# Fused vision-text block on one core: VectorE's low parts and statistics reordered, the second text loaded in two parts, and the text normalisations exchanged between VectorE and ScalarE

### Which function is being tuned?

```python
h = concatenate([patches @ W_tok, txt], axis=1)      # patches: 8 x 64 x 768
x = layernorm(h)                                     # over the 256 features
for q, k, v:  y = x @ W.T                            # 256 x 256
              y = sigmoid(4 * (batchnorm(y) * gamma + beta - 1))   # over all 1536 tokens
qk = heads(q * k) * 16 ** -0.5                       # 16 heads of 16
out = qk @ (v_h.T @ v_h)                             # per batch and head
h = h + out @ Wp.T + bp
x = layernorm(h)
u = layernorm(gelu(x @ ternary(W_fc).T), ln_w, ln_b) # 1024 hidden
return h + u @ ternary(W_proj).T                     # ternary(W): sign(W) where |W| > mean|W| / 2
```

### What was edited?

The second text is loaded in two halves of two tiles, the second of them behind the fifth patch chunk (`load_embed(4)`). VectorE takes the statistics of the first text, then those of two tiles of the second, then normalises the first text, then takes the statistics of the other two. ScalarE normalises the second text, behind the high parts of the first, and makes its four image copies two ahead of the second text's high parts and two behind them; GpSimd's offsets now belong to the second text. Later, the low parts of pair 3 stand ahead of the statistics of hidden tile 2, those of tile 3 move behind the second `g_lo`, and those of tiles 4 and 5 both stand behind the fourth.

```diff
-STATISTICS_AFTER = (((3,), (4,), (), (5,)), ((6, 7), (8,), (9,), (10,)), ((11,), (), (), ()))
+STATISTICS_AFTER = (((), (3,), (), (4, 5)), ((6, 7), (8,), (9,), (10,)), ((11,), (), (), ()))
...
+            def load_second_text(half):
+                t0 = 2 * GROUP_TILES + 2 * half
+                sp.dma_start(h[:, t0:t0 + 2, :], text_in[1][:, 2 * half:2 * half + 2, :]).then_inc(text_loaded[1 + half], 16)
...
             load_embed(2)
-            load_text(0)
+            load_first_text()
             load_embed(3)
-            load_text(1)
+            load_second_text(0)
             load_embed(4)
+            load_second_text(1)
...
-            act.wait_ge(text_loaded[0], 16)
-            act.wait_ge(text_offset_ready, 1)
-            for i, t in enumerate(tiles_of(first)):
-                act.activation(xn[:, t, :], h[:, t, :], ACT.Identity, bias=text_offset[:, i:i + 1],
-                               scale=norm_rstd[:, 0, t:t + 1]).then_inc(xn_ready[0], 1)
             act.wait_ge(w_v_loaded, 16)
             w_hi(V)
             for k in range(DIM_CHUNKS):
                 xT_hi(k, first)
-            for t in range(IMAGE_TILES):
+            act.wait_ge(text_loaded[1], 16)
+            act.wait_ge(text_loaded[2], 16)
+            act.wait_ge(text_offset_ready, 1)
+            for i, t in enumerate(tiles_of(second)):
+                act.activation(xn[:, t, :], h[:, t, :], ACT.Identity, bias=text_offset[:, i:i + 1],
+                               scale=norm_rstd[:, 0, t:t + 1]).then_inc(xn_ready[1], 1)
+
+            def image_copy(t):
                 bank = full(("embed", t))
                 act.wait_ge(norm_stat, 2 * GROUP_TILES + t + 1)
                 act.activation(h[:, t, :], bank[:, 0:DIM], ACT.Copy).then_inc(embed_ready, 1)
+
+            image_copy(0)
+            image_copy(1)
             for k in range(DIM_CHUNKS):
                 xT_hi(k, second)
+            image_copy(2)
+            image_copy(3)
...
-            ts = slice(GROUP_TILES * first, GROUP_TILES * (first + 1))
-            pool.wait_ge(norm_moment, GROUP_TILES)
+            ts = slice(GROUP_TILES * second, GROUP_TILES * (second + 1))
+            norm_rsqrt(1, first)
+            pool.wait_ge(norm_moment, 2 * GROUP_TILES)
             pool.tensor_scalar(text_minus_mean[:, :], norm_moments[:, 0, ts, 0], -1.0, None, ALU.mult)\
                 .then_inc(text_minus_mean_ready, 1)
-            norm_rsqrt(1, first)
+            norm_rsqrt(2, second)
             pool.wait_ge(text_minus_mean_ready, 1)
-            pool.wait_ge(norm_rstd_ready, 1)
+            pool.wait_ge(norm_rstd_ready, 2)
             pool.tensor_tensor(text_offset[:, :], text_minus_mean[:, :], norm_rstd[:, 0, ts], ALU.mult)\
                 .then_inc(text_offset_ready, 1)
-            norm_rsqrt(2, second)
...
             norm_statistics(0, 0, tiles_of(first))
             dve.wait_ge(text_loaded[1], 16)
-            norm_statistics(0, GROUP_TILES, tiles_of(second))
-            normalise(1, second)
+
+            def first_text_normalised():
+                normalise(0, first)
+                dve.wait_ge(text_loaded[2], 16)
+
+            norm_statistics(0, GROUP_TILES, tiles_of(second), second_half=first_text_normalised)
             w_lo(V)
...
             g_statistics(0, 1)
+            x2_lo(3)
             g_statistics(0, 2)
-            x2_lo(3)
```

More of the change, by code:

```diff
@@ L289, in block @@
         bank_full = [sem(f"bank_full{b}") for b in range(8)]
-        text_loaded = [sem("text_loaded_g1"), sem("text_loaded_g2")]
+        text_loaded = [sem("text_loaded_g1"), sem("text_loaded_g2_a"), sem("text_loaded_g2_b")]
         w_v_loaded, w_kq_loaded = sem("w_v_loaded"), sem("w_kq_loaded")
@@ L385, in load_embed, with load_first_text @@
                 sp.dma_start(embed[:, f, :], embed_in[f]).then_inc(embed_loaded[f], 16)
-            def load_text(n):
-                sp.dma_start(h[:, GROUP_TILES * (n + 1):GROUP_TILES * (n + 2), :], text_in[n])\
-                    .then_inc(text_loaded[n], 16)
+            def load_first_text():
+                sp.dma_start(h[:, GROUP_TILES:2 * GROUP_TILES, :], text_in[0]).then_inc(text_loaded[0], 16)
+            def load_second_text(half):
+                t0 = 2 * GROUP_TILES + 2 * half
+                sp.dma_start(h[:, t0:t0 + 2, :], text_in[1][:, 2 * half:2 * half + 2, :]).then_inc(text_loaded[1 + half], 16)
             load_embed(0)
@@ L1013, in full, with norm_statistics @@
                 return psum[:, BANK[what], :]
-            def norm_statistics(layer, done, tiles, embedded=False, between=None):
+            def norm_statistics(layer, done, tiles, embedded=False, between=None, second_half=None):
                 for t in tiles:
+                    if second_half is not None and t == tiles[2]:
+                        second_half()
                     source = full(("embed", t))[:, 0:DIM] if embedded else h[:, t, :]
```

### What did one profiled run look like?

How to read it: one execution, slowest core, us unless ns; L and a number is a source line. 1 busy time by engine, 2 the same in 40 slices (tenths; PEclk the granted TensorE clock), 3 DMA queues, 4 the chain that set the end, 5 groups by cost and what they waited for, 6 DMA issues and landing times.

```text
span 125.3 us, 2535 instructions
## 1 busy us (share of the span) xinstructions
PE 121.1 (97%) x964; PEld 106.8 (85%) x964; DVE 97.2 (78%) x237; ACT 71.8 (57%) x112; POOL 57.7 (46%) x81
## 2 busy tenths in 40 slices
PE   7999999999999999999999998999999999999991
PEld 7888887888888797889986785888899899999990
DVE  0028698998969985769899999998899959995621
ACT  4001949999999367876147578686944647440000
POOL 1004303012110537179859999598939896300000
PEclk9999999999999999999999999999999999999999
DMA  4999993011000030005000000000001110012212
GB/s 124 298 406 396 411 412 124 5 41 45 0 0 3 0 89 5 0 7 167 0 0 0 0 5 3 0 3 0 5 0 42 42 42 30 17 56 70 84 51 80
DMA packets 4772, 9.59 MB, mean 77 GB/s; under 512 B 660, under 2 KB 2712, under 8 KB 4504
## 3 DMA queue, kind: packets, MB, share of 16 engines
q1 hardware_dynamic: 4760, 9.43, 21.5%
HBM read 7.32 MB, written 1.58 MB: 71 GB/s over the span
## 4 chain that ended last, share of the span: by engine, by line
PE 91%; DVE 6%; ACT 0%; issue 0%; POOL 0%; DVEq 0%; POOLq 0%
PE psum L438 19%; PE psum L498 18%; PE psum L444 10%; PE psum L626 9%; PE psum L596 7%; PE psum L587 7%; DVE g_stats L1118 3%; PE psum L619 3%; PE psum L566 3%; PE psum L540 3%; PE psum L571 2%; PE psum L567 2%; PE psum L453 2%; PE psum L465 2%; PE psum L516 2%; DVE x2T_low L1052 1%
## 5 line engine op out<-in xcount | busy, mean ns | idle before, releaser
L438 PE MATMUL psum<-down_sign,gT_hi 128*128 128x256 f32 x96 | 23.6, 286 | 0.0
L438 PE MATMUL psum<-down_sign,gT_lo 128*128 128x256 f32 x96 | 23.3, 283 | 0.0
L811 ACT ACTIVATE gT_hi<-psum,columns 128x512 fp32r<-128x512 f32 x24 | 15.1, 688 | 7.9 <-PE psum L444 7.8
L438 PEld LDWEIGHTS psum<-down_sign,gT_lo 128*128 128x128 f32 x96 | 18.4, 191 | 0.1
L438 PEld LDWEIGHTS psum<-down_sign,gT_hi 128*128 128x128 f32 x96 | 18.3, 191 | 0.1
L1133 DVE SCALAR_TENSOR_TENSOR gT_lo<-psum,columns,gT_hi 128x512 fp32r<-128x512 f32 x24 | 16.9, 745 | 1.6 <-ACT gT_hi L811 1.5
L805 ACT ACTIVATE g<-psum,norm_rstd 128x1024 f32<-128x1024 f32 x12 | 13.4, 1116 | 7.3 <-PE psum L596 5.8
L1118 DVE BATCH_NORM_STATS2 g_stats<-g 128x6 f32<-128x512 f32 x24 | 15.2, 675 | 0.0
L769 ACT ACTIVATE act_qkv<-psum,bn_shift,bn_slope 128x512 f32<-128x512 f32 x18 | 12.7, 777 | 3.0 <-DVE bn_shift L1093 3.0
L1019 DVE BATCH_NORM_STATS2 norm_stats<-h 128x6 f32<-128x256 f32 x20 | 7.3, 414 | 9.0 <-DMA h<-text_in 9.0
L587 PE MATMUL psum<-up_sign,x2T_hi 128*128 128x512 f32 x48 | 13.8, 410 | 0.0
(11 more groups left out here) (104 smaller groups left out, 243.6 us busy)
## 6 DMA issues: line engine op xcount, KB each, us to landing
embed<-embed_in SPq DMA_DIRECT2D x6, 384.0 KB, 6.3
out<-h SPq DMA_DIRECT2D x12, 128.0 KB, 1.7
h<-text_in SPq DMA_DIRECT2D x2, 512.0 KB, 7.1
w_up<-w_up_in SPq DMA_DIRECT2D x1, 1024.0 KB, 9.7
w_down<-w_down_in SPq DMA_DIRECT2D x1, 1024.0 KB, 11.7
w_qkv<-w_qkv_in SPq DMA_DIRECT2D x1, 512.0 KB, 8.5
spread_parts<-row_parts_home SPq DMA_DIRECT2D x1, 512.0 KB, 4.0
w_qkv<-w_qkv_in SPq DMA_DIRECT2D x1, 256.0 KB, 7.8
```

The costliest lines, as they stand in the source:

```text
L438: last = pe.matmul(dst, stationary, moving, start=(i == 0), stop=(i == len(pairs) - 1))
L811: act.activation(gT_hi[s % 2][:, c, :], full(("gT", c, order[s])), ACT.Copy, scale=ln_w[:, c:c + 1])\
```

### How fast was the old version?

| | before |
|---|---|
| time, median of 3 runs | 127.27 us (126.69 to 127.46) |
| the profiled execution's own time | 127.21 us |
| its span in the trace | 125.3 us |
| TensorE (PE) busy | 121.1 us, 97% |
| VectorE (DVE) busy | 97.2 us, 78% |
| ScalarE (ACT) busy | 71.8 us, 57% |
| GpSimd (POOL) busy | 57.7 us, 46% |
| chain that ended last | PE 91%, DVE 6% |

### What did the forecast say?

TensorE, busy 97% of the span, bounds the kernel, so only its waits can be won: 127.3 us less 0.9 to 1.0 later, plus 0.3 at the start, some 126.6 us; predicted 126.5 us, range 125.7 to 127.3.

### Did it help?

New time over old: 0.9913, so faster.

The changed kernel takes 126.01 us (median of 9 runs, 125.48 to 126.52), the kernel before 127.27 us on the same chip (9 runs, 126.69 to 127.88). The ratio is 0.9913, with a 95% interval of 0.9891 to 0.9934: about 1.1 us, or 0.9%, faster (the two medians lie 1.26 us apart). The profiled execution took 126.12 us, its span 124.3 us beside 125.3 us.

What follows compares the result with a forecast made beforehand.

Steps and rivals of the forecast that it cites:

- two short waits for VectorE near 77 and 82 us: Later stage: TensorE's 0.6 us idle and 0.2 us late transpose go once VectorE's list is reordered; 0.8 to 1.0 us won.
- the second wait: Later stage: TensorE's 0.2 us wait for a gT_lo goes, as statistics of tile 3 come behind the second gT_lo pair.
- The gain reaches the end: Later stage: VectorE regains its old place at about 89.5 us, the claimed gT_lo are in time by some tenths.
- the cost of the start: Start: ScalarE about 0.6 us later, image low parts ready at about 24.3 us, wanted at 23.98 us; costs 0.3 us.
- its normalisation of the second text: Start, ScalarE: normalisation at about 15.8 to 17.9 us, then image high parts near 23.0 instead of 22.36 us.
- an earlier normalisation of the first text: Start: finds TensorE busy with patches until 13.7 us, so only the 0.2 us in front of L476 may go.
- the image's low parts: Start: ready at about 24.3 us, wanted by TensorE at 23.98 us; costs 0.3 us and swallows the 0.2 us.

### Why was the prediction right on the whole, and where it missed?

The forecast was 126.5 us, in a range of 125.7 to 127.3, most likely within 1%; the kernel went from 127.27 to 126.01 us, ratio 0.9913.

**The main cause.** TensorE is busy 97% of the span, and the gain is, but for some tenths, the removal of its two short waits for VectorE near 77 and 82 us. With the two late edits alone (the low parts of pair 3 ahead of the statistics of hidden tile 2, and the new table of statistics) the kernel took 125.97 us beside 127.18 us for the kernel before, ratio 0.9905; from the first up product to the last instruction its trace is 1.04 us shorter, and the full change 1.05 us shorter. The prediction said 0.8 to 1.0 us for this, from the wait of 0.6 us, a late weight load and the order of VectorE's list. That step was right and a little small, since the first wait cost more than its length: the chain gives the eight transposes behind the first wait 1.09 us, and the eight with the second wait among them 0.45 + 0.66 us, in the kernel before,

```profile
77.66 1.09 PE psum L444 x8
...
81.48 0.45 PE psum L444 x4
...
81.93 0.66 PE psum L444 x4
```

and 0.87 us for either eight in the changed kernel, where TensorE comes to them without a stop; the first of them:

```profile
77.13 0.87 PE psum L448 x8
```

That is 0.22 and 0.24 us; with the 0.60 us of waiting it makes the 1.05 us. The 0.24 us are the second wait itself, the 0.22 us come on top of the first.

**Each late edit needs the other.** The prediction said that the second wait goes only with the statistics of tile 3 behind the second gT_lo. It didn't say that without this the first edit is worth nothing, which the runs showed. With the low parts moved alone the kernel took 127.18 us beside 127.18 us: the 0.60 us wait went, and TensorE waited 0.73 us four microseconds later, for banks that the second gT_lo pair frees. With the table alone it took 126.93 us (ratio 0.9986, not resolved), and its later stage was 0.24 us shorter in the trace. With the low parts alone the later stage was not shorter at all (59.46 us beside 59.37), and that and 0.24 us make no 1.05 us.

**The gain reaches the end.** The prediction held that VectorE's two statistics in a row would only bring it back to its old place at about 89.5 us, and that the gT_lo pairs would still be in time. In the changed kernel's timeline:

```profile
89.41 1.36 DVE L1146 SCALAR_TENSOR_TENSOR gT_lo<-psum,columns,gT_hi 128x512 fp32r<-128x512 f32 x2
...
90.61 1.04 PE L448 MATMUL psum<-squares,g 128*128 128x128 f32 x8
```

This pair of gT_lo started at 89.53 us in the kernel before and the transposes at 91.60 us, so VectorE is where it was, with TensorE 1 us closer behind it, and TensorE still doesn't wait.

**The step that failed: the cost of the start.** The prediction charged 0.3 us net for the loads, the exchanged normalisations and the split image copies. With that half of the change alone the kernel took 127.02 us beside 127.18 us, ratio 0.9987 (0.9959 to 1.0015): no loss, and by the traces a gain of 0.2 to 0.3 us. With the gain of the later stage as measured (1.05 us) and 0.2 us won instead of 0.3 lost, the sum is 127.27 - 1.05 - 0.2 = 126.0 us, which is what was measured. The term had two errors.

First, ScalarE is less late than I computed. I put its normalisation of the second text at 15.8 to 17.9 us and the image's high parts at 23.0 us. The timeline of the changed kernel has the first nearly there and the second at 22.40 us:

```profile
15.98 2.08 ACT L829 ACTIVATE xn<-h,text_offset,norm_rstd 128x256 f32<-128x256 f32 x4 [0.22 <-POOL text_offset L986]
...
17.97 0.63 ACT L835 ACTIVATE h<-psum 128x256 f32<-128x256 f32 x2
...
18.50 1.07 ACT L755 ACTIVATE xnT_hi<-psum 128x512 fp32r<-128x512 f32 x2
...
19.45 0.67 ACT L835 ACTIVATE h<-psum 128x256 f32<-128x256 f32 x2
...
19.98 0.65 ACT L752 ACTIVATE w_qkv_hi<-w_qkv 128x512 fp32r<-128x512 f32 x1
...
20.50 1.94 ACT L846 ACTIVATE up_abs<-w_up 128x2048 f32<-128x2048 f32 x1
...
22.40 1.11 ACT L755 ACTIVATE xnT_hi<-psum 128x512 fp32r<-128x512 f32 x2
```

The first five durations add up to 5.10 us, but the sixth line starts 4.52 us after the first: on an engine that works without a gap each shown duration reaches 0.09 to 0.14 us into the next. I had added durations where starts must be subtracted; these 0.58 us are about the whole error of 0.6 us. The Trainium skill (Perfetto Trace Analysis, "Per-instruction lifecycle: what the profiler-reported window actually captures") states that the reported window of ScalarE and VectorE ends only with the acknowledgement of the write, while the next instruction may begin its prefetch when execution ends. By that rule such windows can overlap, and the trace agrees, by about 0.1 us each.

Second, the prediction held that an earlier normalisation of the first text could win at most 0.2 us, since TensorE multiplies patches without a gap until 13.7 us. The trace of the kernel before does have no gap there, but TensorE's next claim is on the first text's low parts, and these came late through VectorE, which normalised the second text ahead of them:

```profile
13.84 1.39 DVE L1033 TENSOR_SCALAR xn<-h,norm_moments,norm_rstd 128x256 f32<-128x256 f32 x4 [1.13 <-POOL norm_rstd L906]
...
15.74 1.29 DVE L1044 TENSOR_TENSOR xnT_lo<-psum,xnT_hi 128x512 fp32r<-128x512 f32 x2
```

In the changed kernel that normalisation is ScalarE's, behind the high parts, and the low parts come sooner although the text landed later:

```profile
15.43 1.28 DVE L1057 TENSOR_TENSOR xnT_lo<-psum,xnT_hi 128x512 fp32r<-128x512 f32 x2
```

Counted from the landing of the first text (8.60 us before, 8.85 us after) the low parts start after 7.14 us and after 6.58 us, and the V products of the second text after 14.16 and 13.67 us. The other traces agree: 14.16 to 14.20 us in four executions with the old start, 13.66 to 13.67 us in three with the new one. What holds the low parts in the changed kernel is the load of the V weights, for which ScalarE's high part waits until 14.16 us. So TensorE has a lead of 0.5 us there. That it comes from VectorE's order is read from the traces; no run parts the loads, the exchange and the image copies.

The patch products are not the reason, though their run of 40 is 0.49 us shorter in the trace of the changed kernel. The two traces part there ahead of 6.6 us: the first products follow each other in 0.43 us, the later ones in 0.22 us, and the faster pace begins at 6.54 us before and at 5.58 us after. In the four executions with the old start it began anywhere from 4.87 to 6.54 us, so this is not the change's doing; the granted clock reads full throughout, and the cause stays open. Where it began early with the old order of loads, TensorE met the fifth chunk's load: with the new table of statistics alone it waited 0.30 us for it at 11.85 us. In none of the three traces with the new order did it wait for that chunk.

**And where the lead went.** About half of it was given back at the image's low parts, as the prediction feared. TensorE waited there in the changed kernel,

```profile
23.86 0.19 PEld L502 LDWEIGHTS psum<-xnT_hi,w_qkv_hi 128*128 128x128 f32 x1 [0.39 <-DVE xnT_lo L1057]
```

and the 42 projection matmuls from the V products of the second text on took 9.82 us where they had taken 9.55. ScalarE's list is the limit, and in more than one place. With 0.65 us of weight copies moved out from ahead of the image's high parts to behind them, the wait for the low parts was gone, but the stretch still took 9.80 us: TensorE stopped for 0.35 us further on in its list, for a bank that ScalarE's V sigmoids free, and the kernel took 126.00 us (ratio 0.9897, not apart from the changed kernel's 0.9913). What is left of the lead, 0.2 to 0.3 us at the first up product counted from the landing (54.52 to 54.56 us in three traces, 54.75 to 54.82 us in four), lies below what the times resolve.

### What carries over to other kernels?

Where one engine is busy 97%, look only for its waits, and follow each through the list of the engine that it waits for to the *next* wait: a wait that is removed alone can come back whole (here 0.60 us returned as 0.73 us) if the same engine's list still has a block between the pieces that are needed. Edits to such a list are judged together, since their values don't add. Compute the time of a piece in a busy list from the starts of instructions, and before a stage's beginning is advanced, find what holds its end: a lead of TensorE in front of a stage that ScalarE's list paces is given back in part inside it (here 0.25 of 0.5 us).

### What did the runs show of the hardware that I had not expected?

- A stop of TensorE can cost more than the idle time shown: a wait shown as 0.60 us came with eight transposes that took 1.09 us in the chain instead of 0.87. It need not: a wait of a weight load shown as 0.24 us lengthened its eight transposes by 0.24 us.
- Shown durations on a busy ScalarE overlap by 0.09 to 0.14 us each, 0.58 us over five groups.
- The landing of the first text, with the same loads ahead of it, wandered between 8.30 and 9.10 us (VectorE's first statistics) in the seven profiled executions, as much as most of the effects studied here. Lengths counted from it agree within 0.07 us among kernels with the same start (54.75 to 54.82 us to the first up product, and 54.52 to 54.56 us), so marks in two traces are compared by such lengths, not by their times.
- The first patch products follow each other in 0.43 us, the later ones in 0.22 us, and where the pace changes wandered between 4.87 and 6.54 us in four executions of kernels with the same start, at a granted clock that reads full.
